# A four-layer kernel with two serial recurrences: input transfers reordered, weights split gate by gate, and three hardware loops written out

### What is the reference?

```python
def _L0_cond_ref(video, seq, W_z, U_z, C_z, b_z, W_r, U_r, C_r, b_r, W, U, C, b):
    vz = video @ C_z + b_z          # video is the condition
    vr = video @ C_r + b_r
    vh = video @ C + b
    xz = jnp.einsum('btd,de->bte', seq, W_z)
    xr = jnp.einsum('btd,de->bte', seq, W_r)
    xh = jnp.einsum('btd,de->bte', seq, W)
    def step(h, xs):
        xzt, xrt, xht = xs
        z = jax.nn.sigmoid(xzt + h @ U_z + vz)
        r = jax.nn.sigmoid(xrt + h @ U_r + vr)
        hh = jnp.tanh(xht + r * h @ U + vh)
        h_new = (1.0 - z) * h + z * hh
        return (h_new, h_new)
    h0 = jnp.zeros((seq.shape[0], U.shape[0]), seq.dtype)
...
x = x + _L0_cond_ref(cond_1024, x, ...)
x = x + _L1_cond_ref(x, cond_1024, ...)                # gated cumulative sums
x = x + _L2_cond_ref(x, L2_cond_Wk, L2_cond_Wr, ...)   # a second recurrence of 256 steps
x = x + _L3_cond_ref(x, cond_1024, ...)                # five two-layer networks, masked and weighted
```

### What does the change do?

The transfer of C0 is issued first, then the first 128 columns of `X`, W0, U0, the rest of `X`'s first load, and two staging units ahead of the other loads. The three small transfers (condition, bias, identity) are issued by ScalarE instead of SyncE. The halves of W0 and U0 are made in three pieces, one per gate. In chunk 0 the input products come before the condition's share, and step 0, whose state is zero, has no U0 products: the condition's share signals its gates as finished. On TensorE, ScalarE and VectorE the loop is written out.

```diff
         @block.sync
         def _(sp):
+            sp.dma_start(stage_c0, c0).then_inc(in_small, 16)
+            sp.dma_start(X[:, :, 0:2 * CC], xT[:, :, 0:2 * CC]).then_inc(in_first, 16)
             sp.dma_start(stage_w0, w0).then_inc(in_w0, 16)
-            for i in range(N_LOADS):
+            sp.dma_start(stage_u0, u0).then_inc(in_u0, 16)
+            sp.dma_start(X[:, :, 2 * CC:NT], xT[:, :, 2 * CC:NT]).then_inc(in_x[0], 16)
+            for n in range(N_STAGE):
+                sp.dma_start(stage[:, n, :], split[:, n * UNIT:(n + 1) * UNIT]).then_inc(staged[n], 16)
+            for i in range(1, N_LOADS):
                 cols = slice(i * NT, (i + 1) * NT)
                 sp.dma_start(X[:, :, cols], xT[:, :, cols]).then_inc(in_x[i], 16)
-                if i == 0:
-                    sp.dma_start(stage_c0, c0).then_inc(in_small, 16)
-                    for dst, src in ((cond[:, :, :], condT), (b0s[:, :], b0), (I[:, :], ident)):
-                        sp.dma_start(dst, src).then_inc(in_small, 16)
-                    sp.dma_start(stage_u0, u0).then_inc(in_u0, 16)
...
@@ TensorE, chunk0
-                    pe.wait_ge(h_hi_ready, t + 1)
-                    gate_products(R, U0h, U0l, h16, 0, "hi")
...
+                    begun = c == 0 and u == 0
+                    if c == 0 and u == 1:
+                        pe.wait_ge(u0_ready, 3)
+                    if not begun:
+                        pe.wait_ge(h_hi_ready, t + 1)
+                        gate_products(R, U0h, U0l, h16, 0, "hi")
...
-            pe.wait_ge(w0_ready, 1)
             pe.wait_ge(x0_ready, 1)
+            for g in range(3):
+                pe.wait_ge(w0_ready, g + 1)
+                for m in range(K):
+                    project0(0, g, m, start=m == 0)
             pe.wait_ge(v_ready, 1)
-            for g in range(3):
-                condition0(0, g)
-                for m in range(K):
-                    project0(0, g, m)
-            pe.wait_ge(u0_ready, 1)
+            for g, signal in enumerate((r_psum, z_psum, hh_psum)):
+                condition0(0, g, start=False).then_inc(signal, 1)
             for c in range(2):
                 chunk0(c * CH, c)
-            with pe.Fori(PAIR, T - 2 * PAIR + 1, PAIR) as t0:
-                for c in range(2):
-                    chunk0(t0 + c * CH, 2 + c)
-            for c in range(T // CH - 2, T // CH):
+            for c in range(2, T // CH):
                 chunk0(c * CH, c)
...
@@ ScalarE; its loop and VectorE's are written out in the same way
+            for dst, src in ((cond[:, :, :], condT), (b0s[:, :], b0), (I[:, :], ident)):
+                act.dma_start(dst, src).then_inc(in_small, 16)
             nc.scalar.preload_act_table(ACT.Sigmoid)
             act.wait_ge(in_w0, 16)
-            nc.scalar.activation(flat4(W0h), stage_w0, ACT.Identity, scale=SPLIT_SCALE).then_inc(w0_hi, 1)
+            for g in range(3):
+                nc.scalar.activation(per_gate(flat4(W0h), g), per_gate(stage_w0, g), ACT.Identity, scale=SPLIT_SCALE)\
+                    .then_inc(w0_hi, 1)
...
@@ VectorE
-            dve.wait_ge(in_w0, 16)
-            dve.wait_ge(w0_hi, 1)
-            nc.vector.scalar_tensor_tensor(flat4(W0l), stage_w0, SPLIT_SCALE, flat4(W0h), ALU.mult, ALU.subtract)\
-                .then_inc(w0_ready, 1)
...
-            dve.wait_ge(in_x[0], 16)
+            dve.wait_ge(in_first, 16)
...
+            def low_parts(lo, hi, full, hi_ready, ready):
+                for g in range(3):
+                    dve.wait_ge(hi_ready, g + 1)
+                    nc.vector.scalar_tensor_tensor(per_gate(flat4(lo), g), per_gate(full, g), SPLIT_SCALE,
+                                                   per_gate(flat4(hi), g), ALU.mult, ALU.subtract).then_inc(ready, 1)
+
+            dve.wait_ge(in_w0, 16)
+            low_parts(W0l, W0h, stage_w0, w0_hi, w0_ready)
...
-            dve.wait_ge(u0_hi, 1)
-            nc.vector.scalar_tensor_tensor(flat4(U0l), stage_u0, SPLIT_SCALE, flat4(U0h), ALU.mult, ALU.subtract)\
-                .then_inc(u0_ready, 1)
+            low_parts(U0l, U0h, stage_u0, u0_hi, u0_ready)
```

More of the change, by code:

```diff
@@ L182, in build @@
         in_w0, in_u0, in_small, in_late = sem("in_w0"), sem("in_u0"), sem("in_small"), sem("in_late")
-        in_eb2 = sem("in_eb2")
+        in_eb2, in_first = sem("in_eb2"), sem("in_first")
         in_x = [sem(f"in_x{i}") for i in range(N_LOADS)]
@@ L223, in build @@
         stage_c0 = pre[:, 2 * 3 * K * D:3 * 3 * K * D].rearrange("p (g k n) -> p g k n", g=3, k=K)
+        per_gate = lambda w, g: w[:, g * K * D:(g + 1) * K * D]
         def piece(n):
@@ L259, in _ @@
                 sp.dma_start(dst, src).then_inc(in_late, 16)
-            for n in range(N_UNITS):
-                if n >= N_STAGE:
-                    sp.wait_ge(stage_free, 3 * (n - N_STAGE + 1))
+            for n in range(N_STAGE, N_UNITS):
+                sp.wait_ge(stage_free, 3 * (n - N_STAGE + 1))
                 m = min(UNIT, W1_PIECES * PIECE + SPLIT - n * UNIT)
@@ L353, in _, with condition0, project0 @@
             last.then_inc(v_psum, 1)
-            def condition0(c, g):
+            def condition0(c, g, start=True):
                 for h in range(2):
                     v = v0_parts[:, h:h + 1, g * K * B:(g + 1) * K * B]
[L359 to L364, removed]
+                    last = nc.tensor.matmul(bank[2 * g + c % 2][:, 0:CC * K].rearrange("p (t n) -> p t n", t=CH), I64[:, :],
+                                            v.broadcast_to([P, CH, K * B]), start=start and h == 0, stop=False,
+                                            skip_group_check=True)
+                return last
+            def project0(c, g, m, start=False):
+                project(RZH[c % 2][g][:, :, m, :], W0h[:, g], W0l[:, g], m, x_parts[:, c % 2], start=start)
             def project1(n, psum=P1 * K * 2):
@@ L377, in chunk0 @@
                     h16 = hs16[:, :, 1]
-                    pe.wait_ge(h_hi_ready, t + 1)
-                    gate_products(R, U0h, U0l, h16, 0, "hi")
[L380 to L383, removed]
+                    begun = c == 0 and u == 0
[4 more added lines that the diff above has]
+                        gate_products(R, U0h, U0l, h16, 0, "hi")
+                        pe.wait_ge(h_lo_ready, t + 1)
+                        gate_products(R, U0h, U0l, hl_, 0, "lo").then_inc(r_psum, 1)
+                        gate_products(Z, U0h, U0l, h16, 1, "hi")
+                        gate_products(Z, U0h, U0l, hl_, 1, "lo").then_inc(z_psum, 1)
                     ahead = c < T // CH - 1
@@ L386, in chunk0 @@
                         project0(c + 1, (u - 1) // K, (u - 1) % K)
[L387 to L390, removed]
+                    if not begun:
+                        pe.wait_ge(rh_hi_ready, t + 1)
+                        gate_products(H, U0h, U0l, rhh, 2, "hi")
+                        pe.wait_ge(rh_lo_ready, t + 1)
+                        gate_products(H, U0h, U0l, rhl, 2, "lo").then_inc(hh_psum, 1)
                     if ahead and u < 2:
@@ L558, in _ @@
             act.wait_ge(in_u0, 16)
-            nc.scalar.activation(flat4(U0h), stage_u0, ACT.Identity, scale=SPLIT_SCALE).then_inc(u0_hi, 1)
+            for g in range(3):
+                nc.scalar.activation(per_gate(flat4(U0h), g), per_gate(stage_u0, g), ACT.Identity, scale=SPLIT_SCALE)\
+                    .then_inc(u0_hi, 1)
             def gate1(n, psum=P1 * K * 2):
```

### What does the profiler show before the change?

One profiled execution on the slowest core, in us unless ns is written; L12 is line 12 of the kernel. 1 busy time (PEld: TensorE's weight loads), 2 busy tenths in 40 slices (PEclk: granted clock), 3 DMA queues, 4 the chain that ended last, 5 costly groups with the idle time before them and its releaser, 6 DMA issues.

```text
span 1227.9 us, 59075 instructions
## 1 busy us (share of the span) xinstructions
PE 1103.5 (90%) x24226; PEld 996.7 (81%) x24226; DVE 983.9 (80%) x5029; ACT 627.2 (51%) x3088; POOL 0.2 (0%) x4
## 2 busy tenths in 40 slices
PE   5889888988898889887469999999999999999996
PEld 5778777877787777776358998899899899999986
DVE  4688888888888888888878878877887877777779
ACT  2444444444444444443346666666666666666674
POOL 0000000000000000000000000000000000000000
PEclk9999999999999999999999999999999999999999
DMA  5100000000000000000000000000000000000002
GB/s 190 29 15 26 26 26 13 26 26 26 13 26 26 26 13 26 26 22 5 20 3 3 3 3 3 3 3 3 4 3 3 3 3 3 3 3 3 3 3 70
DMA packets 10081, 22.48 MB, mean 18 GB/s; under 512 B 1976, under 2 KB 4160, under 8 KB 9920
## 3 DMA queue, kind: packets, MB, share of 16 engines
q1 hardware_dynamic: 9920, 20.22, 5.6%
HBM read 18.12 MB, written 2.10 MB: 16 GB/s over the span
## 4 chain that ended last, share of the span: by engine, by line
PE 76%; DVE 14%; ACT 5%; issue 3%; DMA 1%; SPq 0%; DVEq 0%; ACTq 0%
PE bank L314 25%; PE bank L473 15%; PE bank L482 14%; PE bank L292 9%; PE bank L443 6%; PE bank L437 6%; DVE hs L762 4%; ACT pre L609 4%; DVE pre L773 1%; DVE rh_hi L879 1%; DVE X L1187 1%; DVE X L957 1%; PE bank L359 1%; DVE X L895 1%; DMA pre<-in_ident 1%
## 5 line engine op out<-in xcount | busy, mean ns | idle before, releaser
L473 PE MATMUL bank<-early,Sh 128*128 128x128 f16 x2272 | 234.0, 220 | 4.6 <-DVE early L987 4.6
L482 PE MATMUL bank<-Sh,early 128*128 128x256 f16 x1136 | 231.1, 273 | 5.0 <-DVE early L1044 4.9
L314 PE MATMUL bank<-hs,early 128*128 128x8 f16 x4096 | 186.9, 169 | 53.6 <-DVE hs L762 50.9
L314 PEld LDWEIGHTS bank<-hs,early 128*128 128x128 f16 x4096 | 149.0, 105 | 93.9 <-DVE hs L762 89.7
L473 PE MATMUL bank<-early,Sl 128*128 128x128 f16 x1136 | 204.9, 220 | 0.0
L473 PEld LDWEIGHTS bank<-early,Sh 128*128 128x128 f16 x2272 | 182.8, 98 | 6.7 <-DVE early L987 6.4
L678 ACT ACTIVATE early<-bank,eb1s 128x128 f32<-128x128 f32 x568 | 170.6, 356 | 10.6 <-PE bank L473 5.7
L437 PE MATMUL bank<-h_parts,Sl 128*128 128x8 f16 x3072 | 151.9, 167 | 19.8 <-DVE h_parts L1023 19.4
L437 PEld LDWEIGHTS bank<-h_parts,Sl 128*128 128x128 f16 x3072 | 119.1, 97 | 51.1 <-DVE h_parts L1023 38.2
L482 PE MATMUL bank<-Sl,early 128*128 128x256 f16 x568 | 155.1, 273 | 0.0
L650 ACT ACTIVATE stage<-fg_sum 128x32 f32<-128x32 f32 x256 | 59.3, 232 | 165.6 <-DVE fg_sum L1007 165.5
(11 more groups left out here) (149 smaller groups left out, 2320.0 us busy)
## 6 DMA issues: line engine op xcount, KB each, us to landing
stage<-in_split SPq DMA_DIRECT2D x32, 384.0 KB, 3.2
X<-in_xT SPq DMA_DIRECT2D x4, 512.0 KB, 8.8
out<-rows_last SPq DMA_DIRECT2D x16, 128.0 KB, 2.4
pre<-in_w SPq DMA_DIRECT2D x1, 768.0 KB, 4.3
pre<-in_c SPq DMA_DIRECT2D x1, 768.0 KB, 6.7
pre<-in_u SPq DMA_DIRECT2D x1, 768.0 KB, 7.5
early<-in_eb SPq DMA_DIRECT2D x1, 640.0 KB, 3.8
stage<-in_split SPq DMA_DIRECT2D x1, 256.0 KB, 3.5
```

The source lines that it names most:

```text
L314: last = nc.tensor.matmul(psum[:, m, :], w[:, gate, k, m * P:(m + 1) * P], a[:, k * B:(k + 1) * B], start=False, stop=False, skip_group_ch ...
L473: last = nc.tensor.matmul(out_, w[:, m, cols], x[:, h, k, :], start=k == 0 and n == 0, stop=k == K - 1 and n == 2)
L482: last = nc.tensor.matmul(acc, part[:, t % 2, j, :], w[:, m, f * D:(f + 1) * D], start=f == 0 and n == 0, stop=False, skip_group_check=True)
```

### How fast was the old version?

| | us |
|---|---|
| median of 3 runs | 1228.86 |
| lowest and highest run | 1227.91, 1230.06 |
| profiled execution, its own time | 1229.94 |
| profiled execution, span of the trace | 1227.9 |
| TensorE busy in the span | 1103.5 (90%) |
| VectorE busy | 983.9 (80%) |
| ScalarE busy | 627.2 (51%) |

### What was expected?

The prediction took a serial path as the bound: the recurrence waits for its first gates, and each step for the last. Start and loop summed to -6.5 - 2.8 = -9.3 us, giving 1219.5 us, range 1217.3 to 1222.0.

### Faster or slower?

Run time went down by 0.81%.

| | before | after |
|---|---|---|
| median, us | 1228.87 (4 runs) | 1219.13 (4 runs) |
| lowest and highest, us | 1227.91, 1230.06 | 1217.98, 1219.49 |
| ratio, 95% interval | | 0.9919 (0.9901 to 0.9936) |
| profiled execution, span, us | 1227.9 | 1217.7 |
| VectorE / ScalarE busy, us | 983.9 / 627.2 | 968.5 / 621.2 |

A forecast was written before the change was run, and what follows sets the result against it.

The forecast's parts named there:

- The start: Ahead of the recurrence: condition products begin at about 6, first state scan near 14.8 instead of 21.35, about 6.5 us earlier.
- The loop: In the recurrence's steps: 14 turns x 0.2 us saved, 2.8 us, all on the chain; other steps gain nothing.
- Behind the recurrence: After the recurrence's steps: nothing there waits for a transfer that the reordering delays much, so no term in the sum.
- The strongest way to the other side: Fetching the written-out program costs 0.055 us on each of 240 steps from chunk 2: 13.2 us lost, about 1232.7; slower: 0.04.

### Why was the prediction right?

The main cause is the start: the first step of the recurrence now comes 7.0 us earlier (first state scan at 14.34 instead of 21.35 us), and since every step waits for the last, the end comes earlier by as much. With the new start alone, and the loop kept, the kernel was 6.6 us faster (ratio 0.9944, 0.9927 to 0.9960). The rest is the loop. The forecast was 1219.5 us, the measured time 1219.13.

**The start, forecast 6.5 us.** The prediction had the condition products begin at about 6 instead of 10.87, and they began at 5.96. It took W0 for ready near 8.3 us and U0 near 11.1; ScalarE began to take them apart at 8.51 and 10.41. The first scan was put at 14.8, 0.9 us behind the end of the condition's share near 13.9, and came at 14.34, 0.9 us behind the first sigmoid at 13.44: each gate signals alone, so the sigmoid didn't have to wait for the whole share. The gain has two parts:

- 4.9 us because the products begin sooner. What they waited for was never C0 alone: before, C0 landed at 8.6 us (issued at 1.89, 6.7 us to land) and the identity, queued behind it, at 10.83. On ScalarE's queue the identity lands 4.3 us after its issue instead of 7.3. With C0 put back behind W0, and the small transfers left on ScalarE's queue, the products began at 7.92, when C0 landed; so C0's place in the queue is worth 2.0 us, and the identity's own queue together with the shorter load of `X` ahead of C0 the other 2.9. How these two share it was not tried; by the landings of before, an estimate is 2.2 for the identity (10.83 less 8.6) and 0.7 for C0's earlier landing. The Trainium skill, "DMA: Bandwidth & Descriptors", section "Queues, rings and completion order", says that a DMA engine takes packets from its queues in turn; the identity's earlier landing fits that, 4.3 us against 7.3, though less was also issued ahead of it (0.9 MB instead of 2.0).
- 2.1 us between the first condition product and the first scan (8.38 us instead of 10.48). Step 0's U0 products, which multiply a state of zero, made 1.24 of them: with these put back the distance was 9.62 us. The other 0.86 remain for the new order, in which the input products run while VectorE takes the condition's share apart (at 11.29 to 11.96, with TensorE at work from 11.10), and for the halves made gate by gate, with which the first gate's products need not wait for all of W0. Neither was run alone. Some of the start is left: VectorE makes U0's low halves until 13.77 and then four products with the zero state until 14.25, while ScalarE's tanh was done at 14.04, so leaving those products out could bring up to 0.3 us (an estimate from these rows, not tried).

**The loop, forecast 2.8 us.** The mechanism is right: the steps that cross a turn are 0.2 us longer, and these long steps go with the loop. The 255 steps take 558.24 us instead of 560.65, 2.4 us less; between the two kernels with the new start, the one with the loop kept (561.43) and the changed one, it is 3.2. With the loop alone written out they take 558.4 us, and the kernel was 1.35 us faster (0.2 to 2.6 by its interval). That the forecast lies between 2.4 and 3.2 is partly luck, for the 2.4 are not 14 x 0.2. The loop of 14 bodies goes back only 13 times, so the long steps are 13 x 0.2 = 2.6 us. Two steps of each turn took 2.21 us for 2.19 and were shortened too, 0.03 x 28 = 0.8, where the prediction had the other steps gain nothing. One step of before's trace, the 25th, took 2.39 us without a turn, 0.2 more than in any other trace. Against that, 0.2 is lost once at the entry of chunk 2 (2.37 us, 2.19 before), and the remaining steps take 2.189 us on average for 2.184, 1.0 in all. These 1.0 are not shown to be a price of the written-out program: with the loop kept and the start alone new, the same steps already take 2.188. The turn's cost is VectorE's: with the loop kept on VectorE alone the steps took 561.6 us and each turn had a step of 2.38 to 2.42 us, in which the reset gate lay ready for 0.23 us until VectorE took it up; with the loop kept on TensorE and ScalarE, and VectorE written out, they took 557.7 us, as many as on the same chip without any loop. The Trainium skill, "Advanced Engine Details and Errata", section "Control Flow Timing", has about 108 ns for a compare-and-branch and about 51 ns for a branch that is always taken; the 0.2 us measured for a turn are more than either, and no run here divides them.

**Behind the recurrence the forecast had no gain and no loss.** In the two profiled executions 0.8 us more came from there, most likely not by the change. From the recurrence's last scan to layer 2's first one both take 15.23 us. Layer 2's 256 steps then take 1.15 us less in the kernel after, in one step, the twentieth: 3.94 us before, 2.79 after; what follows these steps takes 0.4 us more. The step falls where TensorE's matmuls change pace. In the timeline of before, the same product on either side of it:

```profile
641.03 0.31 PE L473 MATMUL bank<-early,Sh 128*128 128x128 f16 x1
...
643.69 0.22 PE L473 MATMUL bank<-early,Sh 128*128 128x128 f16 x1
```

The records of that execution have a granted clock of 1.00 throughout, so only the matmuls tell it; those of the kernel with the loop alone written out have both levels of the clock, 0.50 (1.2 GHz) from about 24 us up to this place and 1.00 (2.4 GHz) from here on. That kernel's 255 steps take 558.4 us with records of 0.50, the changed kernel's 558.24 with records of 1.00, so a mean record like the 0.998 of before doesn't tell the pace of the recurrence. The table by window of the kernel with the loop alone written out (stretch, length, busy time of PE, PEld, DVE, ACT, POOL, granted clock, share of DMA, GB/s):

```profile
630.00:638.00 8.00, 6.30 (x136) 5.89 (x135) 5.29 (x30) 3.71 (x20) 0.00 (x0) 0.50 0.01 3
638.00:640.00 2.00, 2.00 (x36) 1.93 (x33) 1.53 (x8) 1.56 (x9) 0.00 (x0) 0.86 0.03 8
640.00:641.00 1.00, 1.00 (x37) 1.00 (x35) 0.41 (x3) 0.20 (x3) 0.00 (x0) 1.00 0.03 8
```

The clock rises in the steps of layer 2 in which TensorE takes up layer 3's products as well, and the moment differs from trace to trace: over eight kernels, all with the same program from there on, this step took 2.32, 2.33, 2.58, 2.69, 2.79, 3.09, 3.21 and 3.94 us. In the five whose records show both levels it is the longer the later the clock rises, from 2.32 us with the rise about 1.4 us ahead of the step to 3.21 with the rise about 1.3 us into it. The kernel before had the longest in its profiled execution; each kernel has one trace, so how far this step varies within one kernel is not shown. The Trainium skill, "TensorE: Matmul & The Clock Gate", Part 1, says that the number of slow matmuls ahead of the rise differs between runs of one kernel; these traces fit that, with a spread of 1.6 us in one step of the same code.

**The strongest way to the other side was fetching:** 0.055 us on each of 240 steps would have made 1232.7 us. More was fetched, 3.68 MB of instructions (3.10 + 0.58 on the two instruction queues) for 2.26 before, but no such loss shows: the steps that no turn touches take 2.189 us with the loop written out and 2.188 with it kept behind the same start. Even if all that the other steps lost against before (1.0 us) and the longer entry of chunk 2 (0.2) came from fetching, which was not tried, it would be 1.2 us where 13.2 were feared.

### What carries over to other kernels?

Where a serial recurrence sets the end, count what stands ahead of its first step like any step of it: the order of the first transfers, a small transfer queued behind large ones, the order of the first products, and work on a state of zero were worth 7.0 us together here, the whole loop 2.4 to 3.2. When several transfers signal one semaphore, find the one that lands last; moving a small one to another engine's queue was part of 2.9 us here. The price of a hardware loop is read from the longer step at its turn and from the engine that starts late there with its operand ready; here it was VectorE alone, and in the one run that wrote out only that engine the steps took no longer than with all three written out.

### What did the runs show of the hardware that was not expected?

- A turn of the loop cost 0.2 us on VectorE and nothing that the steps show on TensorE and ScalarE (557.7 us for 255 steps with the loop on those two, and 557.7 on the same chip without any).
- The step that enters chunk 2 takes 2.37 us when all three engines are written out and 2.19 when all three enter a loop there. With the loop on VectorE alone it takes 2.27, with VectorE alone written out 2.29, so about half of it goes with VectorE and half with the other two. The cause was not found.
- The same first transfers landed up to 0.6 us apart between executions: the condition products began at 10.87 and 11.48 us with the old start, and between 5.95 and 6.47 with the new one.
- The moment at which TensorE's clock rises differed between executions, and with it one step of layer 2 took 2.32 to 3.94 us, a spread of 1.6 us, more than half of what the loop brought; a single profiled execution can't measure a change of that size by its span, only by the stretch in which it acts.
